# Three small edits to a fused state-space and expert-routing kernel on one core: when the log decays are split, one column of ones, and which engine adds the residual at the end

## The chip, the cores and the metric

One core of one Trainium2 chip runs the whole program. The metric is the device time in microseconds (us); before the change it is 856.48 us, the median of three runs (853.7 to 857.66).

## What is computed

The reference is a residual block with two halves, over 8 sequences of 1024 tokens with 128 features:

```python
x = x + _layernorm(_L0_attn_ref(_layernorm(x)))     # gated state-space mixer
x = x + _layernorm(_L0_ffn_ref(_layernorm(x)))      # 8 experts, the best 2 of each token
```

The parts that matter here are these:

```python
lcs = jnp.cumsum(dt_c * A, axis=1)                  # log decays, cumulated in a chunk
M = jnp.exp(jnp.where(mask, diff, -jnp.inf))        # diff: differences of log decays
G = jnp.einsum('blhn,bihn->bhli', C_c, B_c)
intra = jnp.einsum('bhli,bihp->blhp', M * G, x_c)
...
y = y * silu(z)
y = rmsnorm(y, w_norm_out)                          # needs the sum of squares of y
return residual + y @ w_out_proj
```

## The kernel before, in words

The 8192 tokens are 64 tiles of 128 tokens (t), and 16 groups of four tiles (g; the tile in its group is i). In the first stage all five engines run through the tiles in the order written out in `pe_body`, `act_body`, `dve_body` and `pool_body`. While group g is scanned, the projections of group g + 1 (called f, the "front") are made, a few at each i: h is turned at i = 0, dt and x at i = 0 and 1, B and C at i = 1, 2 and 3, z at i = 3. Engines meet only through semaphores, and each engine runs its own instructions in program order.

The log decays of group f go this way. At i = 2, TensorE makes them (`pe_front` "a", line 709) and VectorE cumulates them into `cs` (line 829). At i = 3, `dve_front` "parts" splits `cs` into a high and a low part in `csplit` (lines 837 and 840). SyncE waits for `part_ready` in `row_copies` and issues sixteen DMAs for the group, four for each tile: `parts<-csplit` (line 1755) and `rows<-csplit` (line 1758), a high and a low one of each. At the start of each tile of group f, `pe_decays` (line 873) waits until the four DMAs of its tile have landed, and multiplies `parts` with `rows`. ScalarE takes the exponential (`m`, line 972).

At i = 3 VectorE also has these to do: the copy of the second block of C out of PSUM (`dve_front` "c1", line 846), which frees a bank that the product z0 (lines 719 to 721) needs next; then the two products `mg` (`dve_scores`, line 1056), which the products of line 943 need; then the parts; then steps of the routing (lines 1298 to 1340); then y (lines 1068 to 1074) and the state (line 1086) of the tile.

The output projection of tile t - 1 is in `pe_out_tile`, which runs in the middle of tile t: four matmul records of line 929 for `y4 @ wo`, then `ysum @ ones` (line 931), which sums the squares over the partitions. `ones` is 128x128, so 128 equal columns come out. `act_out` (line 1005) reads columns 0 to 128 of the bank, of the sums the first alone. Behind `pe_out_tile` come, at i = 0 and i = 3, directly the 128x32 products of `pe_y` (lines 943 and 949). At i = 1 and i = 2, from g = 2 on, transposes and the routing logits (lines 1230 and 1243) stand between.

The second stage runs 91 units of 128 rows, each for one pair of experts (`experts`). A unit is loaded, turned (line 2093), multiplied up (2148) and down (2182, 2185), mixed on VectorE (`dve_mix`, lines 2227 to 2234), given coefficients (2247, 2253 to 2260), normed on ScalarE (`act_norm`, line 2266), and then GpSimd adds x (`pool_out`, line 2273) and scatters the finished rows with an indirect DMA (`pool_return`, line 2278). The loop of GpSimd does `pool_out(v)` and then `pool_return(v - 1)`, and at the end the return of unit 90. VectorE's loop ends with the last coefficients (line 2260).

Of the kernel before, what the change touches and what calls it, by code (L numbers as in the profile page):

```python
# [6 lines left out]
ALU = mybir.AluOpType  # L7
# [8 lines left out]
BATCH, SEQ, D = 8, 1024, 128  # L16
# [31 lines left out]
UNITS = (TOK + NPAIR * (P - 1)) // P  # L48
# [114 lines left out]
def attention(nc, buffers, xall, banks, hidden, w_norm_in, w_in, conv_w, conv_b, w_dt, b_dt, a_log,  # L163
              d_skip, w_norm_out, w_out, wg_d, w1_d, b1_d, b2_d, rows_d, pairs_d):

    def keep(name, shape, dt=F32):
        return nc.alloc_sbuf_tensor(name, shape, dt)
# [4 lines left out]
    def sig(name, per=1):  # L172
        return Signal(nc, name, per)

    PE, DVE, SE, PL = nc.tensor, nc.vector, nc.scalar, nc.gpsimd
# [3 lines left out]
    ones = keep("ones", [P, P])  # L179
# [9 lines left out]
    parts = keep("parts", [P, 2, 2, GT], F32R)  # L189
# [17 lines left out]
    ysum = keep("ysum", [P, P])  # L207
# [112 lines left out]
    oo_done = sig("out_projected")  # L320
# [488 lines left out]
    def dve_front(dve, f, par, fr, key, seq=0):  # L809
        if key == "h":  # L810
            dve.wait_ge(thi_ready.sem, thi_ready.of(f))
            if due(f - 1):
                dve.wait_ge(fr_done.sem, fr_done.of(f - 1, 16))
            DVE.tensor_tensor(tlo[:], fr.bank("h")[:], thi[:].bitcast(F32), ALU.subtract).then_inc(tlo_ready.sem, 1)  # L814
        if key in ("dt0", "dt1"):
            n = int(key[2])

            dve.wait_ge(dta_ready.sem, dta_ready.of(f, n + 1))

            if n == 0 and due(f - 1):  # L820
                dve.wait_ge(fr_done.sem, fdone(f - 1, "a"))
            DVE.tensor_scalar(dtv[:, n, :], fr.bank(key)[:], bdt[:, n:n + 1], 0.0, ALU.add, ALU.max
                              ).then_inc(dtv_ready.sem, 1)
        if key == "a":

            dve.wait_ge(fr_done.sem, fdone(f, "a"))
            if due(f - 1):
                dve.wait_ge(part_ready.sem, part_ready.of(f - 1))
            DVE.tensor_tensor_scan(cs[:], ones[:], fr.bank("a")[:, 0:P], 0.0, ALU.mult, ALU.add
                                   ).then_inc(scan_ready.sem, 1)  # L830
        if key == "parts":

            dve.wait_ge(scan_ready.sem, scan_ready.of(f))
            if due(f - 2):
                for i in range(TG):
                    dve.wait_ge(rows_ready[par][i], ROW_COPIES * seq)
            DVE.tensor_copy(csplit[:, par, 0, :], cs[:]).then_inc(part_ready.sem, 1)
            dve.wait_ge(part_ready.sem, part_ready.of(f, 1))

            DVE.tensor_tensor(csplit[:, par, 1, :], cs[:], csplit[:, par, 0, :].bitcast(F32), ALU.subtract  # L840
                              ).then_inc(part_ready.sem, 1)
        if key == "c1":
            dve.wait_ge(fr_done.sem, fdone(f, "c1"))
            if due(f - 2):
                dve.wait_ge(yy_done.sem, yy_done.of((f - 2) * TG + TG - 1))
            DVE.tensor_copy(ct[par][:, 1, :], fr.bank("c1")[:]).then_inc(ctd_ready.sem, 1)
# [72 lines left out]
    def pe_out_tile(pe, t, tp, last=False):  # L919
        pe.wait_ge(y4_ready.sem, y4_ready.of(t))  # L920
        pe.wait_ge(ysum_ready.sem, ysum_ready.of(t))
        if last:

            pe.wait_ge(state_ready.sem, state_ready.of(t))
        else:
            pe.wait_ge(btok_ready.sem, btok_ready.of(t + 1))
        bank = banks[7]
        for n in range(NB):
            PE.matmul(bank[:, 0:D], y4[:, n, :], wo[:, n, :], start=n == 0, stop=n == NB - 1)  # L929

        PE.matmul(bank[:, D:2 * D], ysum[:], ones[:], start=True, stop=True).then_inc(oo_done.sem, 1)

    def pe_y(pe, t, i, g, par, tp, first_tile):
        pe.wait_ge(xtok_ready.sem, xtok_ready.of(t))
# [567 lines left out]
    def dve_body(dve, t, i, g, f, par, tp, fr, dyn, norm, moe, seq, end_of_batch, begin, fu):  # L1502
        has_post = not (isinstance(g, int) and g == 0)
        fseq = seq if fu else seq + 1
        if f is not None and i == 0:
            dve_front(dve, f, fu, fr, "h")
        if f is not None and i == 1:
            dve_front(dve, f, fu, fr, "dt0")
            dve_front(dve, f, fu, fr, "dt1")
            dve_conv(dve, f, fu, range(0, 2))  # L1510
        if f is not None and i == 2:
            dve_conv(dve, f, fu, range(5, NB * KC))
        if f is not None and i == 3:
            dve_front(dve, f, fu, fr, "c1")
        dve_scores(dve, t, tp)
        if i == 0 and norm:
            dve_stats(dve, g + 2, dyn)
        if begin:
            dve_row_constants(dve, 1)
        if i == 0 and has_post and not (isinstance(g, int) and g == 1):  # L1520
            dve_post2(dve, g - 2, dyn)
        if f is not None and i == 1:
            dve_conv(dve, f, fu, range(2, 5))
        if i == 2 and has_post:
            dve_post1(dve, g - 1, 1 - par, dyn)
            dve_post1_stats(dve, g - 1)
        if f is not None and i == 3:
            dve_front(dve, f, fu, fr, "parts", fseq)
        for q in plan("stats", g, i):
            dve_route_stats(dve, q)  # L1530
        for q in plan("first", g, i):
            dve_route_first(dve, q)
        for q in plan("second", g, i):
            dve_route_second(dve, q)
        for q in plan("index", g, i):
            dve_route_index(dve, q)
        if moe and i in (1, 2):
            moe.dve_table(dve, 0, i - 1)
        if f is not None and i == 2:
            dve_front(dve, f, fu, fr, "a")  # L1540
        dve_y(dve, t, i, par, tp)
        dve_state(dve, t, tp, end_of_batch)
# [299 lines left out]
def experts(nc, buffers, xall, banks, att, rows_d, pairs_d, w2_d, out):  # L1842
# [4 lines left out]
    def sig(name, per=1):  # L1847
        return Signal(nc, "moe_" + name, per)

    PE, DVE, SE, PL = nc.tensor, nc.vector, nc.scalar, nc.gpsimd  # L1850
    IN, YR, HN, HT, HID, WR, QR = 24, 12, 6, 3, 3, 6, 3
# [55 lines left out]
    block_in = sb("block_in", [P, IN, ROW])  # L1907
# [4 lines left out]
    y = sb("y", [P, YR, D])  # L1912
# [31 lines left out]
    coef = sig("out_coefficients")  # L1944
    normed = sig("out_normed")
    added = sig("x_added")
    returned = [nc.alloc_semaphore(f"moe_rows_returned{n}") for n in range(YR)]

    def returns(slot, units):
# [291 lines left out]
    def dve_spread(dve, q):  # L2241
        m, w, c = quad_of(q)
        dve.wait_ge(stats.sem, stats.of(last_of(q)))
        dve.wait_ge(weight_sum.sem, weight_sum.of(q))
        if q >= QR:
            dve.wait_ge(normed.sem, normed.of(last_of(q - QR)))
        DVE.scalar_tensor_tensor(out=c[:, 0, :], in0=w[:, 3, :], scalar=LN_EPS, in1=m[:, :, 1], op0=ALU.mult,
                                 op1=ALU.add).then_inc(spread.sem, 1)
# [19 lines left out]

    rows_out = out.rearrange("b n d -> (b n) d")

    def pool_out(pl, u):
        pl.wait_ge(normed.sem, normed.of(u))
        PL.tensor_tensor(y[:, u % YR, :], y[:, u % YR, :], block_in[:, u % IN, 0:D], ALU.add).then_inc(added.sem, 1)  # L2273

    def pool_return(pl, u):
        pl.wait_ge(added.sem, added.of(u))
        pl.wait_ge(token_kept.sem, token_kept.of(quad_with(u)))
        PL.indirect_dma_start(rows_out, bass.IndirectOffsetOnAxis(token[:, u % IN:u % IN + 1], 0), y[:, u % YR, :], None,  # L2278
                              bounds_check=TOK - 1, oob_is_err=False).then_inc(returned[u % YR], 16)
# [64 lines left out]
    def vector_program(dve):  # L2344
        dve_skip(dve, 0)
        for u in range(UNITS + 4):
            if u < UNITS:
                att.dve_tail(dve, u)
            if u in (12, 13):
                dve_table(dve, 1, u - 12)  # L2350
            if u == 20:
                dve_skip(dve, 1)
            if u in COEF_AT:
                dve_coef(dve, COEF_AT[u])
            if u < UNITS and not by_act(u):
                dve_hidden(dve, u)
            if 2 <= u < UNITS + 2:
                dve_mix(dve, u - 2)
                if u - 2 in SPREAD_AT:
                    dve_spread(dve, SPREAD_AT[u - 2])  # L2360

    def gpsimd_program(pl):
        for u in range(UNITS + NORM_LAG):
            if u < UNITS:
                att.pool_tail(pl, u)
            if u in TOKENS_AT:
                pool_tokens(pl, TOKENS_AT[u])
                pool_share_sums(pl, TOKENS_AT[u])
            for v in normed_at(u):
                pool_out(pl, v)  # L2370
                if v:
                    pool_return(pl, v - 1)
        pool_return(pl, UNITS - 1)
# [36 lines left out]
```

## Time and profile before

| | |
|---|---|
| time, median of 3 runs | 856.48 us (853.7 to 857.66) |
| time of the profiled execution | 853.14 us |
| span, first to last instruction | 851.3 us |
| PE busy | 773.7 us (91%) |
| DVE busy | 687.8 us (81%) |
| ACT busy | 634.1 us (74%) |
| POOL busy | 478.7 us (56%) |
| mean granted clock of TensorE | 0.976 |

The span is that of the profiled execution; 1.84 us lie around it. The first stage ends some 615 us after the start. PE, DVE, ACT, POOL and SP are TensorE, VectorE, ScalarE, GpSimd and SyncE; PEld is TensorE's weight load, which runs beside its matmuls. Matmuls are pipelined and a record's end is modelled, so records of PE overlap: the distance between two starts tells more than one record's length. An fp32 matmul stands as two records.

### The profile page before, as it was taken

To read this page: it belongs to the slowest core of one execution; us is meant where nothing else is said; L and a number is where in the kernel's file an instruction comes from. 1 tells how busy PE (TensorE), PEld (TensorE's weight loads), DVE (VectorE), ACT (ScalarE), POOL (GpSimd) and SP (SyncE) were. 2 spreads that over 40 slices of the span, in tenths; PEclk is the share of its full clock that TensorE was granted. 3 is DMA by queue.
4 is the path that set the end of the run, shared out by engine and by line. 5 is a ranking of instruction groups with operands and counts; after the bars stand their busy time and mean duration, and the time that the engine had idled before them with its cause. 6 is when DMAs were issued, how large, how long until landed. Compare 5 with 4: busy or idle time off the path is not lost.

```text
span 851.3 us, 24780 instructions
## 1 busy us (share of the span) xinstructions
PE 773.7 (91%) x7882; PEld 672.3 (79%) x7882; DVE 687.8 (81%) x2236; ACT 634.1 (74%) x1575; POOL 478.7 (56%) x910
## 2 busy tenths in 40 slices
PE   4799999999999999999999999998798799999990
PEld 2587788778778788788878778886688799999990
DVE  6776787879889898898989889799778688888880
ACT  3787887888878788787888877875478577777770
POOL 7333352454546446464564546545556877777784
PEclk9999999999999999999999999999789999999995
DMA  6300000010102022030212000002165477666630
GB/s 182 66 2 6 4 5 6 14 28 18 49 11 63 14 69 74 26 98 13 28 46 71 13 12 14 12 8 66 39 176 142 133 199 186 180 184 184 183 99 0
DMA packets 61322, 57.96 MB, mean 68 GB/s; under 512 B 17863, under 2 KB 45021, under 8 KB 61195
## 3 DMA queue, kind: packets, MB, share of 16 engines
q1 hardware_dynamic: 56235, 47.80, 22.3%
q0 software_dynamic: 4960, 8.58, 3.1%
q8 instruction: 66, 1.08, 0.6%
q14 instruction: 61, 0.50, 0.2%
HBM read 44.14 MB, written 19.99 MB: 75 GB/s over the span
## 4 chain that ended last, share of the span: by engine, by line
PE 52%; POOL 15%; issue 15%; DMA 5%; SPq 5%; DVE 5%; ACT 2%; POOLq 1%; DVEq 0%; ACTq 0%
PE bank L886 7%; POOL out_dram L2278 6%; PE bank L719 6%; PE bank L960 5%; PE bank L721 5%; PE bank L720 5%; PE bank L873 4%; POOL moe_y L2273 4%; DMA rows<-csplit 3%; PE bank L943 3%; SPq L1755 2%; PE bank L929 2%; PE bank L904 2%; PE bank L949 2%; PE bank L897 2%
## 5 line engine op out<-in xcount | busy, mean ns | idle before, releaser
L1047 POOL TENSOR_TENSOR y<-y,zt 128x256 f32<-128x256 f32 x64 | 46.9, 734 | 178.9 <-DVE y L1074 177.3
L972 ACT ACTIVATE m<-bank 128x512 f32<-128x512 f32 x128 | 69.1, 592 | 59.0 <-PE bank L873 59.0
L1056 DVE TENSOR_TENSOR mg<-bank,m 128x512 f32<-128x512 f32 x128 | 82.3, 684 | 30.2 <-PE bank L886 29.6
L2185 PE MATMUL bank<-moe_w,moe_hid 128*128 x728 | 106.7, 277 | 0.0
L2278 POOL DMA_INDIRECT out_dram<-moe_y,moe_token x91 | 91.1, 1002 | 19.8 <-issue 10.9
L2148 PE MATMUL bank<-moe_h_turned,moe_w_now 128*128 128x128 f32 x728 | 99.5, 281 | 0.8 <-DMA moe_w_now<-pair_weights 0.7
L719 PE MATMUL bank<-thi,whi 128*128 128x512 f32 x224 | 96.0, 428 | 1.8 <-DVE tlo L814 1.8
L2185 PEld LDWEIGHTS bank<-moe_w,moe_hid 128*128 128x128 f32 x728 | 96.1, 193 | 0.1
L2148 PEld LDWEIGHTS bank<-moe_h_turned,moe_w_now 128*128 128x128 f32 x728 | 91.0, 197 | 1.8 <-issue 1.7
L720 PE MATMUL bank<-tlo,whi 128*128 128x512 f32 x224 | 89.4, 399 | 0.0
L721 PE MATMUL bank<-thi,wlo 128*128 128x512 f32 x224 | 89.4, 399 | 0.0
L2159 ACT ACTIVATE moe_hid<-bank,moe_w_now 128x128 f32<-128x128 f32 x212 | 60.4, 368 | 29.7 <-PE bank L2148 29.2
L886 PEld LDWEIGHTS bank<-ct,bt 64*128 64x128 f32 x1024 | 63.8, 192 | 23.4 <-issue 23.4
L1385 POOL DMA_INDIRECT pair_rows<-xall,row_index x64 | 67.3, 1052 | 25.8 <-issue 11.6
L886 PE MATMUL bank<-ct,bt 64*128 64x128 f32 x1024 | 76.1, 289 | 0.0
L960 PEld LDWEIGHTS bank<-xw,btok 128*128 128x128 f32 x512 | 62.8, 193 | 12.8 <-issue 12.8
L805 DVE SCALAR_TENSOR_TENSOR xt<-xraw,cw,xt 128x512 f32<-128x512 f32 x96 | 71.5, 796 | 0.5
L960 PE MATMUL bank<-xw,btok 128*128 128x64 f32 x512 | 71.6, 284 | 0.0
L1013 POOL TENSOR_TENSOR ysum<-y 128x128 f32<-128x128 f32 x64 | 29.7, 464 | 70.5 <-ACT y L997 70.5
L873 PE MATMUL bank<-rows,parts 128*128 128x512 f32 x128 | 46.6, 446 | 13.7 <-DMA rows<-csplit 13.7
L2227 DVE TENSOR_SCALAR moe_y<-bank,moe_shares 128x128 f32<-128x128 f32 x91 | 31.4, 345 | 27.1 <-PE bank L2185 27.0
L929 PEld LDWEIGHTS bank<-wo,y 128*128 128x128 f32 x256 | 37.7, 193 | 18.0 <-issue 13.9
(253 smaller groups left out, 2166.2 us busy)
## 6 DMA issues: line engine op xcount, KB each, us to landing
moe_w_now<-pair_weights SPq DMA_DIRECT2D x91, 259.0 KB, 2.9
moe_block_in<-pair_rows SPq DMA_DIRECT2D x91, 66.5 KB, 2.4
pair_weights<-in_L_ffn_W_dram SPq DMA_DIRECT2D x31, 128.0 KB
parts<-csplit SPq DMA_DIRECT2D x128, 8.0 KB
rows<-csplit SPq DMA_DIRECT2D x128, 4.0 KB
pair_rows<-spare_row SPq DMA_DIRECT2D x29, 66.5 KB
out_dram<-moe_y,moe_token POOLq DMA_INDIRECT x91, 3.3
pair_rows<-xall,row_index POOLq DMA_INDIRECT x64
```

The lines of the kernel that those rows point to most:

```text
L719: PE.matmul(bank[:], whi[:, w], thi[:], start=True, stop=False)
L720: PE.matmul(bank[:], whi[:, w], tlo[:], start=False, stop=False)
L721: mm = PE.matmul(bank[:], wlo[:, w], thi[:], start=False, stop=True)
L805: DVE.scalar_tensor_tensor(out=xt[par][:, n, :], in0=src, scalar=cw[:, n, k:k + 1], in1=xt[par][:, n, :], op0=ALU.mult, op1=ALU.add).then_ ...
L873: PE.matmul(banks[2 + b][:], parts[:, par, b, c], rows[par][:, :, at:at + HC], start=True, stop=True).then_inc(dd_done.sem, 1)
L886: mm = PE.matmul(banks[4 + q][:, col(j)], bt[par][half, j, col(i)], ct[par][half, j, col(i)], start=True, stop=True, skip_group_check=True)
L960: mm = PE.matmul(banks[7][:, col(j, 2 * HD)], btok[:, col(j)], xw[:, col(j, 2 * HD)], start=True, stop=True, skip_group_check=True)
L972: SE.activation(m[:, b, :, :].rearrange("p h l -> p (h l)"), banks[2 + b][:], ACT.Exp).then_inc(m_ready.sem, 1)
L1056: DVE.tensor_tensor(mg[:, heads, :].rearrange("p h (b l) -> p h b l", b=2), banks[4 + hf][:].rearrange("p (h b l) -> p h b l", h=HH, b=2), ...
L2148: mm = PE.matmul(up_at(u)[:, col(n)], w1c[:, u % WR, col(n)], ht[:, (u // 2) % HT, col(u % 2)], start=True, stop=True, skip_group_check=True)
L2185: mm = PE.matmul(o, hid[:, u % HID, k, n, :], w2[:, bass.ds(e, 1), n, :].rearrange("p o d -> p (o d)"), start=False, stop=n == FB - 1, ski ...
L2278: PL.indirect_dma_start(rows_out, bass.IndirectOffsetOnAxis(token[:, u % IN:u % IN + 1], 0), y[:, u % YR, :], None, bounds_check=TOK - 1, ...
```

## The change

1. The matmul with `ones` streams one column in place of 128.
2. VectorE splits the log decays ahead of the copy of C's second block, and no longer behind the two products `mg`.
3. The last five units' x (units 86 to 90) is added by VectorE, behind all its other work, and GpSimd issues their returns alone. They wait for a semaphore of their own, `added_last`.

```diff
-        PE.matmul(bank[:, D:2 * D], ysum[:], ones[:], start=True, stop=True).then_inc(oo_done.sem, 1)
+        PE.matmul(bank[:, D:D + 1], ysum[:], ones[:, 0:1], start=True, stop=True).then_inc(oo_done.sem, 1)
...
         if f is not None and i == 3:
+            dve_front(dve, f, fu, fr, "parts", fseq)
             dve_front(dve, f, fu, fr, "c1")
         dve_scores(dve, t, tp)
...
-        if f is not None and i == 3:
-            dve_front(dve, f, fu, fr, "parts", fseq)
...
+    added_last = sig("x_added_by_dve")
+    BY_DVE = UNITS - 5
...
+    def dve_out(dve, u):
+        dve.wait_ge(normed.sem, normed.of(u))
+        DVE.tensor_tensor(y[:, u % YR, :], y[:, u % YR, :], block_in[:, u % IN, 0:D], ALU.add
+                          ).then_inc(added_last.sem, 1)
...
     def pool_return(pl, u):
-        pl.wait_ge(added.sem, added.of(u))
+        if u < BY_DVE:
+            pl.wait_ge(added.sem, added.of(u))
+        else:
+            pl.wait_ge(added_last.sem, added_last.of(u - BY_DVE))
...
+        for u in range(BY_DVE, UNITS):
+            dve_out(dve, u)
...
             for v in normed_at(u):
-                pool_out(pl, v)
+                if v < BY_DVE:
+                    pool_out(pl, v)
                 if v:
                     pool_return(pl, v - 1)
```

## Rows read from the trace of the kernel before

**Rows 1.** Busy time by stretch: stretch, length, busy time, granted clock, DMA share, GB/s.
```profile
36.00:596.00 560.00, 537.33 (x5899) 447.26 (x5898) 476.98 (x1441) 444.27 (x991) 277.60 (x490) 1.00 0.12 29
...
617.00:829.00 212.00, 202.68 (x1759) 199.05 (x1758) 169.13 (x665) 158.41 (x515) 159.29 (x306) 0.98 0.63 167
```
**Rows 2.** Waits of PE, whole span: in total, times, the longest (us).
```profile
PE bank L873 <- DMA rows<-csplit: 13.7, 15, 1.6
```
**Rows 3.** Timeline, PE, at a boundary of groups: start, length, engine, line, [idle before].
```profile
395.48 0.61 PE L697 MATMUL bank<-ident,h 128*128 128x128 f32 x4
396.82 0.73 PE L873 MATMUL bank<-rows,parts 128*128 128x512 f32 x2 [0.73 <-DMA rows<-csplit]
```
**Rows 4.** Timeline, DVE, the i = 3 tile ahead of the same boundary.
```profile
389.67 0.69 DVE L846 COPY ct<-bank 128x512 f32<-128x512 f32 x1 [0.49 <-PE bank L721]
390.82 1.29 DVE L1056 TENSOR_TENSOR mg<-bank,m 128x512 f32<-128x512 f32 x2 [0.47 <-PE bank L886]
392.03 0.22 DVE L837 CAST csplit<-cs 128x128 fp32r<-128x128 f32 x1
392.28 0.29 DVE L840 TENSOR_TENSOR csplit<-cs,csplit 128x128 fp32r<-128x128 f32 x1
```
**Rows 5.** Timeline, PE, the same tile: the first matmul of z0.
```profile
391.28 0.48 PE L719 MATMUL bank<-thi,whi 128*128 128x512 f32 x1
```
**Rows 6.** Timeline, SP's queue: first and fourth of the next group's sixteen copies.
```profile
392.60 0.82 SPq L1755 DMA_DIRECT2D parts<-csplit  x1
...
394.99 0.66 SPq L1758 DMA_DIRECT2D rows<-csplit  x1
```
**Rows 7.** Timeline, POOL, the same tile.
```profile
388.73 0.73 POOL L1047 TENSOR_TENSOR y<-y,zt 128x256 f32<-128x256 f32 x1 [3.92 <-DVE y L1074]
...
392.11 1.01 POOL L1385 DMA_INDIRECT pair_rows<-xall,row_index  x1 [0.28 <-issue]
```
**Rows 8.** Timeline, an early group's i = 3 tile: DVE, and POOL beside it.
```profile
62.60 0.69 DVE L846 COPY ct<-bank 128x512 f32<-128x512 f32 x1 [1.34 <-PE bank L721]
...
64.96 0.48 DVE L837 CAST csplit<-cs 128x128 fp32r<-128x128 f32 x1
...
65.31 0.62 POOL L1031 TENSOR_TENSOR decayed<-state,edec 128x256 f32<-128x256 f32 x1
...
65.48 0.60 DVE L840 TENSOR_TENSOR csplit<-cs,csplit 128x128 fp32r<-128x128 f32 x1
```
**Rows 9.** Timeline, DVE and PE, behind the last boundary (group 14 to 15).
```profile
578.57 0.40 DVE L1068 TENSOR_TENSOR y<-bank,edec 128x256 f32<-128x256 f32 x1
...
582.29 0.68 PE L929 MATMUL bank<-wo,y 128*128 128x128 f32 x4 [0.89 <-ACT btok L984]
```
**Rows 10.** Groups by line, PEld: count | busy us, mean ns of one | idle before.
```profile
L931 PEld LDWEIGHTS bank<-ones,ysum 128*128 128x128 f32 x128 | 19.7, 194 | 0.0
```
**Rows 11.** Timeline, PEld: loads of line 931, then of line 943.
```profile
393.09 0.30 PEld L931 LDWEIGHTS bank<-ones,ysum 128*128 128x128 f32 x2
393.51 0.17 PEld L943 LDWEIGHTS bank<-mg,xtok 128*32 128x32 f32 x8
```
**Rows 12.** Timeline, PEld: matmuls of 8 columns (line 1243), then 128x32 ones.
```profile
127.01 0.97 PEld L1243 LDWEIGHTS bank<-wg_centred,mg 128*128 128x128 f32 x8
128.00 0.38 PEld L709 LDWEIGHTS bank<-dtv,hsum 128*32 128x32 f32 x16
```
**Rows 13.** Timeline, POOL, the end: the returns of units 84, 89 and 90.
```profile
831.84 0.99 POOL L2278 DMA_INDIRECT out_dram<-moe_y,moe_token  x1 [0.17 <-POOL moe_y L2273]
...
839.96 0.99 POOL L2278 DMA_INDIRECT out_dram<-moe_y,moe_token  x1 [0.17 <-POOL moe_y L2273]
841.25 0.98 POOL L2278 DMA_INDIRECT out_dram<-moe_y,moe_token  x1 [0.30 <-issue]
```
**Rows 14.** Timeline, the last records of DVE and of ACT.
```profile
831.50 0.20 DVE L2260 SCALAR_TENSOR_TENSOR moe_coefficients<-moe_mv,moe_coefficients 128x1 f32<-128x1 f32 x1 [0.43 <-ACT moe_coefficients L2255]
...
831.37 1.25 ACT L2266 ACTIVATE moe_y<-moe_y,moe_coefficients 128x128 f32<-128x128 f32 x3
```

## The prediction, made before the changed kernel ran

> **What bounds the kernel now.** I read the busy time by stretch first. Between 36 and 596 us PE is busy 537.33 of 560 us at the full granted clock, 2.4 GHz; in the second stage, 617 to 829 us, it is busy 202.68 of 212 [rows 1]. So both stages go at TensorE's pace, and what shortens PE's own chain there moves everything behind it. After 829 us PE has nothing left, and GpSimd alone finishes.
>
> Then the waits of PE. The largest is the one before line 873: 13.7 us in 15 waits, one at each boundary of groups, until `rows<-csplit` has landed [rows 2]. The timeline of a late boundary shows it: PE's transposes of h start at 395.48 and are over by 396.09, and the log decays start at 396.82, 0.73 us later [rows 3]. The longest of the 15 is 1.6 us.
>
> Next, who is late for that wait. On VectorE, `csplit` is finished at 392.28 + 0.29 = 392.57 [rows 4]. SP issues the first copy at 392.60 and the fourth from 394.99 to 395.65 [rows 6], and PE starts 1.17 us after that. So the four copies of the tile take 396.82 - 392.57 = 4.25 us from the end of `csplit`, and that is serial on SP's queue. Only an earlier `csplit` helps.
>
> **Part 1: the split ahead of C's copy.** VectorE idles 0.49 us before C's copy at 389.67, because it waits for the product c1 [rows 4]; in an early group it idles 1.34 us [rows 8]. The two splitting instructions start in this gap, at 389.18. They take 392.57 - 392.03 = 0.54 us where they stand now, beside an indirect DMA of GpSimd [rows 4, 7]. Beside a GpSimd addition they take (65.48 + 0.60) - 64.96 = 1.12 us [rows 8]. In the new place the gate of y runs on GpSimd until 389.46 [rows 7], so I take some 0.7 us, between the two: done at 389.9, some 2.7 us earlier than before. The wait needs 0.73 us, so it goes, with 1.9 us to spare. In early groups the gap is longer (1.34 us) and the split moves by 66.08 - (62.60 - 1.34 + 1.12) = 3.7 us, against 1.6 us at most.
>
> A rule of the Trainium skill speaks against this place (SBUF — State Buffer, Who interferes with whom): a VectorE instruction with two SBUF inputs contends with a GpSimd instruction that reads SBUF, and whichever issues second waits for the whole of the first. By it the split would stand until the gate is through and then run in 0.51 us, some 0.8 us in all in place of 0.7, and 13.1 us would stay the gain; the subtraction's 0.60 us beside GpSimd's addition against 0.29 us beside the indirect DMA agrees with the rule [rows 4, 7, 8].
>
> What is queued behind it. C's copy is 0.2 us later, and in the worst case 0.54 to 1.12 us of split less 0.49 us of gap is 0.63 us. `mg` hides that up to 0.47 us, the time that it waits for PE behind the copy now. The product z0, which needs the copy's bank, starts at 391.28, and the copy ends at 390.36 [rows 4, 5]: 0.92 us of cover. So up to 0.49 + 0.92 = 1.41 us of split cost nothing on PE; above it each us costs one, 15 times. SP's sixteen copies per group come forward by the same 2.7 us; they go out in the same order ahead of the same pair-weight copies. What of the routing and of y stands behind `mg` on VectorE gets 0.5 us earlier.
>
> What is late next at the boundary? ScalarE copies the turned h out ahead of `m`, which takes it about as long as PE needs for line 873, and `tlo` is wanted only for x0, behind the scores and turns. Thus the 14 boundaries to group 14 give back all of their 13.7 - 1.36 = 12.3 us. At the last one, before group 15 (1.36 us), VectorE is late instead: y starts at 578.57 at the end of a closed run of routing steps, and PE then waits 0.89 us for `btok` [rows 9]. There the gain is not the whole of the 1.36 us left but what leaves VectorE's run: the split, 0.54 to 1.12 us by the two places above; I take 0.8. Sum of part 1: 13.1 us; ends 0 and 13.7.
>
> **Part 2: one column of ones.** Both records of line 931 keep their weight loads, of 128x128 fp32. The trace has the case with few columns: line 1243, 8 columns, eight loads in 0.97 us at 0.19 us each [rows 10], so 0.78 / 7 = 0.11 us from one to the next [rows 12]. That is the spacing of the 128-column records too (0.30 - 0.19 = 0.11 us between the two loads of line 931 [rows 10, 11]). So where a 128x128 load follows, nothing is gained. But the 128x32 products don't load while the matmul before them streams: the last load of line 931 starts at 393.20 and the first of line 943 at 393.51, 0.31 us later [rows 11]; behind the 8-column records it is 127.79 to 128.00, 0.21 us [rows 12]. So the change gives 0.10 us where line 943 or 709 comes directly behind line 931: at i = 0 and i = 3 of groups 0 to 14 (29, as there is no tile before the first) and at i = 1 and 2 of groups 0 and 1 (4). 33 x 0.10 = 3.3 us. In the other tiles line 1230 or 1243 follows, and in group 15 PE waits for others. Ends: 0, and 64 x 0.11 = 7.0 us.
>
> **Part 3: the last five adds.** GpSimd goes from the return of unit 84 at 831.84 to that of unit 89 at 839.96 in five steps of 1.62 us, an add and a return each; unit 90's return, with no add between, follows in 1.29 us [rows 13]. Without adds 86 to 90 all six steps are of 1.29 us: the last return starts at 831.84 + 7.74 = 839.58 in place of 841.25, a gain of 1.7 us. VectorE's last instruction ends at 831.70 and the last norms at 832.62 [rows 14]; VectorE adds then at 0.29 us each, as `csplit`'s subtraction of the same size [rows 4], or at 0.60 us beside GpSimd [rows 8]: all five by 834.7 at the worst, and the first return of them is due at 834.4 (831.84 + 2 x 1.29), when its own add is some 2 us old. So no return waits for its add. Ends: 0, and 1.7.
>
> **The sum.** 13.1 + 3.3 + 1.7 = 18.1 us. The second stage keeps its length and moves forward. The profiled execution had 853.14 us (span 851.3, 1.84 around it), so 835.0; the median of the runs lies 3.3 us above it, at 856.48, so 838.4 by it. I say 838.
>
> **The rivals.**
> *A. Another wait takes half of the place of the one removed* (ScalarE's `m` behind the copy of h, or VectorE in the loaded tiles 1 to 3). Against it: PE is idle for 22.7 us of the stage's 560 [rows 1], and the 15 waits are 13.7 us of that [rows 2]. 6.6 + 3.3 + 1.7 = 11.6 us gained: 845.
> *B. Parts 2 and 3 give nothing*, as the drain or the issue is paid anyhow: 13.1 us, 843.
> *C. Matmuls are spaced by their columns*, so that line 931's pair, now 2 x 0.11 us, nearly vanishes everywhere: 64 x 0.20 = 12.8 us in place of 3.3, so 829. Line 1243 speaks against it: 8 columns, and still 0.11 us [rows 12]. The Trainium skill (TensorE: Matmul & The Clock Gate, Back-to-back issue gap) has the rule that leads there, a gap of N/2.4 + 2.5 ns between isolated matmuls.
> *D. The change doesn't do what it says:* the copies wait for something other than `csplit`, so that the 15 waits stay. 5 us gained: 851.5. Against it: SP issues 0.03 us after `csplit`.
> *E. Slower.* The split, now ahead of C's copy, holds VectorE for longer than the cover of 1.41 us (a wait for the copies of two groups before, or for GpSimd's port). Beyond it z0 and `mg` are late for PE at 15 boundaries: (x - 1.41) x 15 us lost against 18.1 gained, so it decides from x = 2.6 us; at 3.2 us it is 865. The longest pair in the trace is 1.12 us.
>
> **How the numbers follow.** Forecast 0.70; A 0.11, B 0.08, C 0.03, D 0.06, E 0.02. The range takes in the forecast with its bounds and A and B: the low end is 13.7 + 7.0 + 1.7 = 22.4 us off the lowest run's 853.7, so 831; the high end is A at 845 and up to 2 us of scatter of the runs, 847. About 0.5% (4.3 us) is what a measurement of this kernel can tell from no change. Faster by more than that: forecast, A, B, C and half of D (851.5 lies near that edge), 0.95; same 0.03; slower 0.02.
>
> **What would show it.** In the changed kernel's trace: line 837 directly behind line 1086 and ahead of line 846; no wait of PE before line 873 (right), or one of 0.3 us and more (A or D); C's copy 0 to 0.6 us later than c1's end and no wait before z0 (if there is one, E); 0.21 us from the last load of line 931 to line 943's first, and 0.11 us between loads (0.31: B; far under 0.11: C); a spacing of 1.29 us between the last six returns, and five adds on VectorE of 0.3 to 0.6 us that end by 834.7 less the 16.4 us of parts 1 and 2. The forecast is wrong if ScalarE or VectorE were as near the bound as PE in the first stage, which would leave PE's new waits at other lines.

## The result and the profile after

The changed kernel takes 834.17 us, the median of 4 runs (831.71 to 836.05), against 857.02 us for the kernel before on the same chip (4 runs, 853.7 to 857.66): a ratio of 0.9739 with an interval of 0.970 to 0.9778, or 22.9 us less (19 to 26). The forecast was 18.1 us less. The profiled execution had 835.43 us against 853.14 before, 17.7 us less.

The busy time of the whole span, from the profile page of the changed kernel:

```profile
PE 769.0 (92%) x7882; PEld 675.8 (81%) x7882; DVE 692.5 (83%) x2241; ACT 632.0 (76%) x1575; POOL 479.7 (58%) x905
```

The work is the same and the span is 18.2 us shorter, 833.1 us. Behind the first change of a line the line numbers are shifted by 1 to 9: the copies of the parts are now lines 1754 and 1757, the last coefficient 2261, GpSimd's add 2279, VectorE's 2274 and the return 2287.

The large wait of [rows 2] has left the top of PE's waits: line 873 now waits 1.1 us in 2 waits, 0.9 us of it at the start of the kernel. The head of that list, changed kernel (in total, times, the longest, us):

```profile
PE bank L2094 <- ACT moe_h L2084: 9.9, 10, 4.1
PE bank L617 <- POOL hmask L498: 6.5, 1, 6.5
PE bank L697 <- ACT h L686: 3.9, 1, 3.9
PE bank L929 <- issue: 3.2, 11, 0.3
PE bank L929 <- ACT btok L984: 2.8, 4, 0.9
PE bank L1230 <- ACT bt L760: 2.7, 13, 0.2
```

The first one stood at 9.2 us before and lies in the second stage; the next two are the start of the kernel. Line 1230 waits 0.2 us in each group for ScalarE: the one place where something else now comes a little late.

VectorE in the i = 3 tile, timeline of the changed kernel (start, length, engine, line, [idle before]); it answers to [rows 4]:

```profile
374.21 0.60 DVE L1086 TENSOR_TENSOR state<-bank,decayed 64x128 f32<-64x128 f32 x2
374.85 0.35 DVE L837 CAST csplit<-cs 128x128 fp32r<-128x128 f32 x1
375.23 0.29 DVE L840 TENSOR_TENSOR csplit<-cs,csplit 128x128 fp32r<-128x128 f32 x1
375.55 0.69 DVE L846 COPY ct<-bank 128x512 f32<-128x512 f32 x1
376.49 1.29 DVE L1056 TENSOR_TENSOR mg<-bank,m 128x512 f32<-128x512 f32 x2 [0.25 <-issue]
```

GpSimd and SP beside it, and PE's first matmul of z0:

```profile
374.38 0.73 POOL L1047 TENSOR_TENSOR y<-y,zt 128x256 f32<-128x256 f32 x1 [3.92 <-DVE y L1074]
```
```profile
375.55 0.82 SPq L1754 DMA_DIRECT2D parts<-csplit  x1
```
```profile
376.94 0.48 PE L719 MATMUL bank<-thi,whi 128*128 128x512 f32 x1
```

The gate on GpSimd (line 1047) serves as the common mark: it stood at 388.73 before [rows 7], so this tile lies 14.35 us earlier. The split ends at 375.52; by the same mark it ended at 392.57 - 14.35 = 378.22. It is 2.70 us earlier and took 0.67 us. C's copy starts at 375.55 in place of 389.67 - 14.35 = 375.32, so 0.23 us later. `mg` still idles 0.25 us, and z0 starts at 376.94 in place of 391.28 - 14.35 = 376.93, so at the same time: the cover held.

PE and PEld at the boundary behind it (answers to [rows 3] and [rows 11]):

```profile
381.04 0.61 PE L697 MATMUL bank<-ident,h 128*128 128x128 f32 x4
381.40 0.70 PE L873 MATMUL bank<-rows,parts 128*128 128x512 f32 x2
```
```profile
378.75 0.30 PEld L931 LDWEIGHTS bank<-ones,ysum 128*128 128x128 f32 x2
379.07 0.39 PEld L943 LDWEIGHTS bank<-mg,xtok 128*32 128x32 f32 x16
```

Line 873 starts 0.36 us after line 697, where it was 1.34 us: 0.98 us gained, and not the 0.73 us that the row showed as idle. The last load of line 931 (378.86) is now 0.21 us ahead of line 943's first, where it was 0.31 us.

GpSimd and VectorE at the end (answers to [rows 13] and [rows 14]):

```profile
815.41 0.99 POOL L2287 DMA_INDIRECT out_dram<-moe_y,moe_token  x1 [0.17 <-POOL moe_y L2279]
816.71 0.97 POOL L2287 DMA_INDIRECT out_dram<-moe_y,moe_token  x1 [0.30 <-DVE moe_y L2274]
...
823.10 0.97 POOL L2287 DMA_INDIRECT out_dram<-moe_y,moe_token  x1 [0.30 <-issue]
```
```profile
815.06 0.21 DVE L2261 SCALAR_TENSOR_TENSOR moe_coefficients<-moe_mv,moe_coefficients 128x1 f32<-128x1 f32 x1 [0.43 <-ACT moe_coefficients L2256]
815.19 1.31 DVE L2274 TENSOR_TENSOR moe_y<-moe_y,moe_block_in 128x128 f32<-128x128 f32 x5
```

The six steps from the return of unit 84 to that of unit 90 take 7.69 us, 1.28 us each; they took 841.25 - 831.84 = 9.41 us. The five adds on VectorE take 1.31 us together and end at 816.5.

### The profile page after: what moved, and what is told of

Read it like the earlier page. It is cut to its first block, busy times and chain, and to the rows that moved or that the text cites. A ratio compares the mean times of both kernels' runs of the same rounds, so it can differ in the third digit from the quotient of the medians.

```text
span 833.1 us, 24780 instructions
## 1 busy us (share of the span) xinstructions
PE 769.0 (92%) x7882; PEld 675.8 (81%) x7882; DVE 692.5 (83%) x2241; ACT 632.0 (76%) x1575; POOL 479.7 (58%) x905
## 3 DMA queue, kind: packets, MB, share of 16 engines
q0 software_dynamic: 4960, 8.58, 3.0%
## 4 chain that ended last, share of the span: by engine, by line
PE 74%; issue 6%; DVE 5%; ACT 5%; POOL 4%; SPq 4%; DMA 1%; POOLq 0%; ACTq 0%; DVEq 0%
PE bank L2149 9%; PE bank L2186 8%; PE bank L886 8%; PE bank L960 7%; PE bank L719 5%; PE bank L721 5%; PE bank L720 5%; PE bank L943 4%; PE bank L873 4%; PE bank L904 3%; PE bank L949 3%; PE bank L929 3%; PE bank L897 3%; PE bank L2183 2%; PE bank L709 2%
## 5 line engine op out<-in xcount | busy, mean ns | idle before, releaser
L1056 DVE TENSOR_TENSOR mg<-bank,m 128x512 f32<-128x512 f32 x128 | 82.3, 684 | 17.2 <-PE bank L886 7.3
L2183 PE MATMUL bank<-ident,moe_w_now 128*128 128x128 f32 x182 | 50.0, 274 | 1.1 <-DVE moe_y L2230 1.0
```

The lines of the kernel that those rows point to most:

```text
L1056: DVE.tensor_tensor(mg[:, heads, :].rearrange("p h (b l) -> p h b l", b=2), banks[4 + hf][:].rearrange("p (h b l) -> p h b l", h=HH, b=2), ...
```

## The experiments

What was to be settled: the runs gained 2 to 5 us more than the forecast. Either the boundary wait is worth more than its recorded idle time (0.98 us at a late boundary), or the column or the adds give more than I had given them. Theory 1 in the expectations is the first of these, with the column at 0.10 us a place and with GpSimd's own work as the bound of the tail; theories 3 and 4 came up on the way. By the "tail" I mean what is left after the last coefficients.

For all runs I use one measure that the scatter of the kernel's start doesn't touch: the time from PE's third turn of h (line 697, group 2's) to its last, 13 distances of groups, and from the last turn to the end of the span (the last part, from here on). The 13 distances hold 13 of the 15 boundary waits; those before groups 14 and 15 lie in the last part. Both are differences of starts read from PE's timeline of each kernel, in us; in the last column is one late distance.

| kernel, profiled execution | 13 distances | last turn to end | late distance |
|---|---|---|---|
| before | 472.36 | 310.51 | 36.41 |
| before, again | 472.87 | 310.19 | 36.41 |
| column alone | 476.17 | 311.89 | 36.30 |
| adds alone | 474.37 | 308.94 | 36.41 |
| split alone | 457.49 | 310.16 | 35.44 |
| split and adds | 457.51 | 308.45 | 35.44 |
| column ahead of `y4 @ wo` | 457.51 | 309.17 | 35.44 |
| changed, 64 columns | 455.93 | 310.09 | 35.32 |
| changed, split behind C's copy | 454.88 | 309.81 | 35.23 |
| changed, first profile | 454.63 | 311.18 | 35.22 |
| changed, beside its parts | 454.58 | 308.64 | 35.22 |
| changed, once more | 454.51 | 308.48 | 35.23 |
| changed, more adds on VectorE | 454.28 | 309.71 | 35.24 |
| changed, less lag | 454.55 | 309.21 | 35.23 |

**The split alone.** The kernel before with one edit:

```diff
         if f is not None and i == 3:
+            dve_front(dve, f, fu, fr, "parts", fseq)
             dve_front(dve, f, fu, fr, "c1")
...
-        if f is not None and i == 3:
-            dve_front(dve, f, fu, fr, "parts", fseq)
```

> The kernel before with the split of the log decays ahead of C's copy, and nothing else of the change. Theory 1 (the wait at a boundary was longer than PE's record of it: the weight load of line 873 stood for 0.97 us where the matmul's idle time says 0.73): a late group is 0.98 us shorter, and the time falls by 16.5 to 17 us, to about 0.980 of before. Theory 2 (the 0.73 us on record was the whole wait, and what was gained beyond the forecast is scatter of the executions or belongs to the other parts): a late group is 0.73 us shorter and the time falls by 13 us, 0.985.

Measured: 837.76 us (5 runs) against 855.33 (23 runs), a ratio of 0.9796 (0.9775 to 0.9817): 17.6 us less. Late groups are 35.44 us long in place of 36.41: 0.97 us in each. The 13 distances shrink by 14.9 us, 1.14 us each. So part 1 is the bulk of the gain, and its boundaries were priced too low. The last part hardly shrinks: 310.16 us against 310.51 and 310.19.

**The column alone.**

```diff
-        PE.matmul(bank[:, D:2 * D], ysum[:], ones[:], start=True, stop=True).then_inc(oo_done.sem, 1)
+        PE.matmul(bank[:, D:D + 1], ysum[:], ones[:, 0:1], start=True, stop=True).then_inc(oo_done.sem, 1)
```

> The kernel before with one column of ones in place of 128, and nothing else. Theory 1: only the stream of the last matmul ahead of a change of tiling is saved, 0.10 us in 33 tiles, so 3.3 to 3.6 us (0.996); a late group is 0.20 us shorter. Theory 2 (the columns shorten every tile, which would hold part of what was gained beyond the forecast): 7 us (0.992), a late group 0.4 us shorter.

Measured: 856.88 us (12 runs), a ratio of 1.001 (0.9979 to 1.0041): no change that could be measured, where 3.3 us less was expected. PE's waits of this kernel say where a part of it went:

```profile
PE bank L873 <- DMA rows<-csplit: 17.9, 16, 2.0
```

It was 13.7 us in 15 waits [rows 2]. The sixteenth, of 2.0 us, is at the start of the kernel; the 15 at the boundaries are 15.9 us, and a late one is 0.1 us longer. What PE wins at i = 3 it waits for at the boundary, since `rows<-csplit` lands when it did. A late group is 36.30 us, 0.1 us less and not 0.2. In this profile the granted clock also fell to half three times between 70 and 260 us, each time behind a boundary wait; more on that below. The clock is the other part: these 12 runs had a mean granted clock of 0.957 to 0.972 (0.966 on average), against 0.967 to 0.976 (0.972) for the kernel before beside them, and their times go with it: the six at 0.966 and below took 858.1 to 863.2 us, the six at 0.968 to 0.972 852.0 to 855.7 us. The kernel before had eleven runs at 0.968 to 0.972, with 855.2 to 860.8 us. So at like clock a gain shows, and the lower clock hides it in the median.

**The adds alone.** The kernel before with `dve_out`, `added_last` and `BY_DVE = UNITS - 5`.

> The kernel before with VectorE adding x for the last five units, and nothing else. Theory: six steps of 1.28 us from the return of unit 84 to that of unit 90 in place of 9.41 us, so 1.7 us (0.998); the first stage keeps its times. Rival: the end of the program hides it (the landing of an earlier return decides), 0 us.

Measured: 853.40 us (12 runs), a ratio of 0.9975 (0.996 to 0.9991): 1.9 to 2.1 us less than 855.33, beside 1.7 forecast. From the last turn to the end it has 308.94 us against 310.51 and 310.19 in the two profiles of before.

**The changed kernel beside its parts.**

> The changed kernel once more, beside its three parts. Theory 1: the parts add up, 16.7 + 3.4 + 1.7 = 21.8 us, about 835 at a before of 857 (0.9745), and how often TensorE's granted clock falls to half in group 15 and behind it moves single executions by some 2 to 3 us. Theory 2 (the forecast's sum was right and the first measurement lucky): 18 us, 0.979.

Measured: 835.17 us (5 runs), a ratio of 0.9757 (0.9734 to 0.9781), 20.2 us less. The three parts alone give 17.6 + 0 + 1.9 = 19.5 us; the sum is about the whole.

**The column once the split is early.** The changed kernel with 128 columns of ones again.

```diff
-        PE.matmul(bank[:, D:D + 1], ysum[:], ones[:, 0:1], start=True, stop=True).then_inc(oo_done.sem, 1)
+        PE.matmul(bank[:, D:2 * D], ysum[:], ones[:], start=True, stop=True).then_inc(oo_done.sem, 1)
```

> The changed kernel, with 128 columns of ones again: the early split and VectorE's adds alone. Theory 1 (with the early split, the column gives 0.10 us at both i = 0 and i = 3, 0.21 us in a group, since the row wait no longer swallows what i = 3 wins): groups of 35.44 us, 3.1 to 3.3 us more than the changed kernel (838 to 839). Theory 2 (the column gives nothing on this chip; what the changed kernel gains beyond the early split is the adds alone): within 1 us of the changed kernel.

> The changed kernel itself, beside the others: 832 to 836 us, late groups of 35.2 us, last six returns 1.28 us apart. It is here to see how much its single executions differ, and whether TensorE's granted clock falls to half between 564 and 604 us in this profile (3 us more from the last turn of h to the end where it does: 311.2 us; 308.6 where it does not).

Measured: 834.96 us (6 runs, 834.13 to 836.48), a ratio of 0.9763 (0.9736 to 0.9789), and 833.89 us (6 runs, 831.65 to 836.56), 0.9751 (0.972 to 0.9783). By the runs the column is worth 1.1 us and not the 3.1 to 3.3 us expected; their scatter doesn't tell it from nothing or from 3 us. The traces do: late groups of 35.44 against 35.22 to 35.23 us in every one of them, and 457.51 against 454.51 us for the 13 distances. So the column gives 3.0 us of PE's time there, 0.21 us a group at two places, as forecast. Each of the two places is 0.10 us.

Sorted by their mean granted clock, the runs show it too. The six runs with 128 columns had a mean clock of 0.973 to 0.978, the six of the changed kernel 0.965 to 0.976. Where the clocks are alike, the 3 us are there: the four runs of the changed kernel at 0.973 and more, in all comparisons, took 831.65 to 832.21 us, the six with 128 columns 834.13 to 836.48 us. So with one column, here as in the column alone, the mean clock was some 0.006 lower, and that took back most of what the column gave in the medians. Why it was lower, no run shows.

**Half of the columns.**

```diff
-        PE.matmul(bank[:, D:D + 1], ysum[:], ones[:, 0:1], start=True, stop=True).then_inc(oo_done.sem, 1)
+        PE.matmul(bank[:, D:D + 64], ysum[:], ones[:, 0:64], start=True, stop=True).then_inc(oo_done.sem, 1)
```

> The changed kernel with 64 columns of ones in place of one. Theory 1 (the next load of another shape waits for the streaming of the last record, at 2.4 columns a ns, beside a constant part): 64 columns take half of the 0.10 us, so the gap to line 943 is 0.25 to 0.27 us and late groups are 35.32 us, between 35.22 (one column) and 35.44 (128). Rival (there is a threshold, or the gap depends on whether the record is full): 35.22 or 35.44 us.

Measured: 836.26 us in one run, late groups of 35.32 us, and the loads, from PEld's timeline:

```profile
380.50 0.30 PEld L931 LDWEIGHTS bank<-ones,ysum 128*128 128x128 f32 x2
380.87 0.39 PEld L943 LDWEIGHTS bank<-mg,xtok 128*32 128x32 f32 x16
```

The last load of line 931 starts at 380.61, so the gap is 0.26 us, between 0.21 and 0.31. The wait of the 128x32 load grows evenly with the columns of the matmul ahead of it, some 0.8 ns a column (0.10 us for 127), on top of 0.21 us. The Trainium skill (TensorE: Matmul & The Clock Gate, Back-to-back issue gap) prices a column at 1/2.4 ns, which for 127 columns is an estimate of 53 ns; this fp32 record shows twice that.

**One column, but not last.**

```diff
+        PE.matmul(bank[:, D:D + 1], ysum[:], ones[:, 0:1], start=True, stop=True, skip_group_check=True)
         for n in range(NB):
-            PE.matmul(bank[:, 0:D], y4[:, n, :], wo[:, n, :], start=n == 0, stop=n == NB - 1)
...
-        PE.matmul(bank[:, D:D + 1], ysum[:], ones[:, 0:1], start=True, stop=True).then_inc(oo_done.sem, 1)
```

> The changed kernel, with the matmul of one column ahead of the two of the output projection, so that one of 128 columns stands directly ahead of line 943's 128x32 products again. Theory 1 (a 128x32 load waits until the matmul before it has streamed, 128 columns or one): from the last 128x128 load to the first of line 943 0.31 us again in place of 0.21, at i = 0 and i = 3, so late groups of 35.43 us in place of 35.22. Rival (the gain of one column is its streaming time wherever it stands, or what is gained at line 943 came from elsewhere): 35.22 us stay.

Measured: 837.92 us in one run, late groups of 35.44 us, the 13 distances 457.51 us: to the hundredth the kernel with 128 columns. The column's gain is not its own streaming time; it exists only where the next load is of another shape.

**Another place for the split.**

```diff
         if f is not None and i == 3:
-            dve_front(dve, f, fu, fr, "parts", fseq)
             dve_front(dve, f, fu, fr, "c1")
+            dve_front(dve, f, fu, fr, "parts", fseq)
```

> The changed kernel, with the two splitting instructions one step later: behind C's copy and still ahead of the two products mg. Theory 1 (the wait before line 873 is worth 0.98 us at a late boundary, as the weight load's idle shows, and any place of the split that is earlier by more than that removes it): the split then ends some 1.7 us earlier than before in place of 2.7, the wait stays gone, mg is 0.54 us later behind 0.47 us of cover, so the distance of the late groups stays at 35.2 us and the time within 1 us of the changed kernel (834 to 836). Theory 2 (the order of ahead of C's copy matters, since mg and what is behind it become late for PE): groups 35.3 to 35.7 us and 1 to 7 us more than the changed kernel.

Measured: 834.27 us (4 runs), a ratio of 0.9756 (0.972 to 0.9792), and late groups of 35.23 us. VectorE's timeline:

```profile
376.14 0.69 DVE L846 COPY ct<-bank 128x512 f32<-128x512 f32 x1 [0.52 <-PE bank L721]
376.86 0.23 DVE L837 CAST csplit<-cs 128x128 fp32r<-128x128 f32 x1
377.12 0.29 DVE L840 TENSOR_TENSOR csplit<-cs,csplit 128x128 fp32r<-128x128 f32 x1
377.33 1.28 DVE L1056 TENSOR_TENSOR mg<-bank,m 128x512 f32<-128x512 f32 x2
```

The split ends 377.41 - 376.14 = 1.27 us after the start of C's copy, where it ended 2.90 us after it [rows 4]: 1.6 us earlier, and that is enough. What counts at a late boundary is to be earlier by more than 0.98 us, not the place ahead of the copy; of the 2.7 us of the change 1.7 lie unused at a late boundary.

**More adds on VectorE.** `BY_DVE = UNITS - 16`, each add in VectorE's loop one step behind its norm:

```diff
-        for u in range(BY_DVE, UNITS):
-            dve_out(dve, u)
+            for v in normed_at(u - 1) if u else ():
+                if v >= BY_DVE:
+                    dve_out(dve, v)
+        for step in range(UNITS + 3, UNITS + NORM_LAG):
+            for v in normed_at(step):
+                dve_out(dve, v)
```

> The changed kernel, with VectorE adding x in the last 16 units in place of the last five; units 75 to 87 inside its loop, three after it. Theory 1 (GpSimd issues a return each 1.29 us without an add and each 1.62 us with one, and is some units late when the last coefficients come): 11 further steps shorten by 0.33 us, so GpSimd has caught up by 3.6 us at most; the last return is then bound by the last norms of ScalarE and the last add. Last return some 2 to 3.6 us earlier than in the changed kernel, 831 to 833 us by the median. Rival (VectorE has no room in its loop for 0.26 us more in each unit, or its coefficients come later and so the norms): last return no earlier or later, 835 to 838.

Measured: 834.96 us (6 runs), a ratio of 0.9766 (0.9735 to 0.9798): no gain where 2 to 3.6 us were expected, and my theory of the tail fell. GpSimd's timeline in that kernel, near the end:

```profile
799.92 0.97 POOL L2287 DMA_INDIRECT out_dram<-moe_y,moe_token  x1 [1.02 <-DVE moe_y L2274]
...
804.22 0.97 POOL L2287 DMA_INDIRECT out_dram<-moe_y,moe_token  x1 [0.83 <-DVE moe_y L2274]
...
812.23 1.09 POOL L2287 DMA_INDIRECT out_dram<-moe_y,moe_token  x1 [0.59 <-issue]
...
821.32 0.97 POOL L2287 DMA_INDIRECT out_dram<-moe_y,moe_token  x1 [0.30 <-issue]
```

GpSimd had caught up and stood idle for finished rows at 799, 803 and 807 us, and yet seven returns were left behind the one at 812.23. So the rows of the last units come in a burst; I put that down to their norms, which lag six or seven units behind, and the next kernel tries it. From the last coefficient (812.74) to the last return it is 8.58 us, no less than the 8.0 us (815.06 to 823.10) of the changed kernel.

**Less lag.** As the last kernel, and with the coefficients in pairs from unit 72 on and the norms five steps behind from there:

```diff
-    FINE = UNITS // 4 * 4 - 4
+    FINE = UNITS // 4 * 4 - 16
...
-        return range(max(0, step - NORM_LAG + (step > FINE + 5)), min(UNITS, step - NORM_LAG + 1 + (step >= FINE + 5)))
+        return range(max(0, step - NORM_LAG + 2 * (step > FINE + 5)), min(UNITS, step - NORM_LAG + 1 + 2 * (step >= FINE + 5)))
```

> As the kernel in which VectorE adds x for the last 16 units, and beside that the coefficients are made in pairs of units from unit 72 on (before from 84) and the norms come five steps behind a unit's start from there, in place of seven and then six. In the former kernel GpSimd stood idle at each other unit (0.7 to 1.9 us before the returns of units 75 to 83, waiting for VectorE's add), and yet seven returns of 1.28 us were left at 812.2 us, as the norms of the last units come together. Theory 3 (the tail is bound by how late the norms come, not by what GpSimd does for each): rows are finished one to two steps earlier, so one or two fewer returns are left behind the last coefficient: from the last coefficient of VectorE to the last return 6.7 us in place of 8.0, or 5.4; 1.3 to 2.6 us less than the changed kernel, 831 to 833 us by the median. Theory 1 kept (it is GpSimd's work that bounds): no less than 8.0 us, and the time of the changed kernel or up to 1 us more, from the further coefficient steps.

Measured: 831.05 us (5 runs, 830.40 to 833.92), a ratio of 0.9715 (0.9688 to 0.9742). Its last coefficient and last return:

```profile
816.21 0.16 DVE L2261 SCALAR_TENSOR_TENSOR moe_coefficients<-moe_mv,moe_coefficients 128x1 f32<-128x1 f32 x1 [0.68 <-ACT moe_coefficients L2256]
```
```profile
821.56 0.97 POOL L2287 DMA_INDIRECT out_dram<-moe_y,moe_token  x1 [0.30 <-issue]
```

That is 5.35 us, as theory 3 had it for two returns fewer. But the last coefficient itself comes later: 207.0 us after VectorE's first mix (line 2228), where it is 206.3 to 206.4 us in the three profiles of the changed kernel. From the first mix to the last return it is 212.4 us, against 214.3, 214.4 and 214.5 us there, but 213.0 us with the split behind C's copy and 213.1 us with the split and the adds, whose tail is the changed kernel's. Between 640 and 670 us the mean granted clock was 0.94 in the three profiles of 212.4, 213.0 and 213.1 us, and 0.89 in the other three. Against its like in clock the gain is thus 0.6 to 0.7 us and not 2, and the last part of the table, 309.21 us, is no shorter than 308.48. The interval of the runs and those of the changed kernel (0.970 to 0.9783) overlap. So the returns left at the end are fewer by this edit, and whether the kernel is faster isn't shown.

**Before, once more.** In the profile of the adds alone one distance is 38.80 us where before has 36.85. The boundary and the clock there, PE's timeline and the busy time by stretch (stretch, length, busy time of PE, PEld, DVE, ACT and POOL, granted clock, DMA share, GB/s):

```profile
249.98 0.61 PE L697 MATMUL bank<-ident,h 128*128 128x128 f32 x4
252.21 1.22 PE L873 MATMUL bank<-rows,parts 128*128 128x512 f32 x2 [1.62 <-DMA rows<-csplit]
```
```profile
251.00:252.00 1.00, 0.00 (x0) 0.00 (x0) 0.69 (x1) 0.22 (x1) 0.37 (x1) 1.00 0.05 11
252.00:253.00 1.00, 0.80 (x2) 0.50 (x2) 0.00 (x0) 0.00 (x0) 0.00 (x0) 0.57 0.04 8
253.00:254.00 1.00, 1.00 (x8) 0.64 (x8) 0.00 (x0) 0.96 (x2) 0.00 (x0) 0.50 0.04 9
```

PE stood idle for 1.62 us, and then its clock was at half, 1.2 GHz, until some 255.5 us; the distance became 1.95 us longer than in the first profile of before. The column alone had this at three boundaries, which with its longer waits made its 13 distances 3.8 us longer than before's.

> The kernel before itself, profiled once more. Theory 4: a wait of 1.1 to 2 us at the boundary ahead of the seventh full group can be followed by a fall of the granted clock to half, for 3 to 4 us, which costs about 2 us; the profiled execution of before on which the forecast rested had none, the profiles of the adds alone and of the column alone had it, and no profile with the early split has it. By it the kernel before shows such falls in many executions: this profile has one behind a boundary between 60 and 300 us with a chance of 2 in 3, its seventh distance between turns of h is then 38.8 to 39.1 us, and its span lies 2 us over the 851.3 us. Rival (the falls belong to those two edits, not to the late split): all distances as in the first profile, 36.85 us for the seventh, and no fall between 45 and 560 us.

Measured: 854.40 us in one run, span 852.5 us, the 13 distances 472.87 us, the seventh full group 37.35 us, and no fall between 40 and 600 us. The expected fall did not come. Two of the four profiles with the late split have such falls and none of the ten with the early split, but neither profile of the kernel before has one. Whether the kernel before loses time in this way in other executions stays open, and so does what makes the clock fall behind one such wait and not behind another of the same length: at the same boundary this profile waited 1.62 us too. The accounts below, of the traces, don't need it.

## Why the prediction was right, and where it was off

**Part 1, the mechanism: right.** The split runs where it was put, 2.70 us earlier (2.7 forecast), in 0.67 us (0.7); C's copy is 0.23 us later (0.2); z0 is not later at all. The Trainium skill (SBUF — State Buffer, Who interferes with whom) has it that a VectorE instruction with two SBUF inputs contends with a GpSimd instruction that reads SBUF. The new place doesn't test that: GpSimd's gate ends at 375.11, and the two-input subtraction starts at 375.23 and takes 0.29 us, as in each of the 15 groups. What took longer beside the gate is the one-input cast, 0.35 us against 0.22 us [rows 4]. In the early group of [rows 8], which the prediction called an agreement, a whole wait would have been 65.93 - 65.48 = 0.45 us and then 0.29 us, 0.74 in all; the subtraction took 0.60 us, so it was slowed, but by less than the whole.

**Part 1, its size: the term that was mis-sized.** I took 12.3 us for 14 boundaries from the idle time of PE, 0.88 us each. The 13 distances shrank by 14.9 us, 1.14 us each. PE's records end late by their model: the four of line 697 are drawn until 396.09, but PEld was through earlier and waited 0.97 us. These rows of before had the right sum, the first from the waits of PEld, the second the last boundary in its timeline:

```profile
PEld bank L873 <- DMA rows<-csplit: 17.2, 15, 1.8
```
```profile
578.40 0.30 PEld L873 LDWEIGHTS bank<-rows,parts 128*128 128x128 f32 x2 [1.50 <-DMA rows<-csplit]
```

Without the last boundary that is 17.2 - 1.5 = 15.7 us, 3.4 more than I took. Of it 0.81 us is the boundary before group 14, and the 14.9 us left are what the 13 distances gave.

**Part 1, the last part: too much.** Here lie the boundary before group 14, the last one, which I gave 0.8 us, and the start of the second stage, which I let move forward unchanged. PE did enter group 15 earlier. The last boundary, before and with the split alone:

```profile
578.41 0.73 PE L873 MATMUL bank<-rows,parts 128*128 128x512 f32 x2 [1.36 <-DMA rows<-csplit]
```
```profile
561.94 0.71 PE L873 MATMUL bank<-rows,parts 128*128 128x512 f32 x2
```

That is 578.41 - 540.79 = 37.62 us behind the last turn of h, and then 561.94 - 526.74 = 35.20 us: 2.4 us won by the two boundaries. But VectorE's first mix comes only 0.4 to 0.8 us earlier behind that turn (84.55 us; 85.35 and 84.93 in the two profiles of before), and the whole last part is 0.0 to 0.35 us shorter. So most of the gain of two boundaries was spent ahead of the second stage. What took it isn't shown: in before the chain there runs over GpSimd's `pair_rows` and the loads of the experts' weights, with the split alone mostly over PE and ScalarE. Nor did the second stage keep its length: from the first mix to the last coefficient the changed kernel has 206.3 to 206.4 us, before 205.4 to 205.5.

**What that makes of the sum.** For the 13 distances the working comes to 11.8 us of boundaries (13.7 - 1.36 less the 0.57 before group 14, by PE) and 28 places of 0.10 us, 14.6 us; the changed kernel gained 17.8 us. For the last part it comes to 0.6 + 0.8 + 0.2 + 1.7 = 3.3 us; it gained 1.5 to 2.0 us in the two later profiles of the changed kernel; the first is told below. The two misses have opposite signs. That the total of 18.1 us lies near the 20.2, 21.7 and 22.9 us of the runs' three comparisons is in part luck.

**Part 2: right in the mechanism and in the place.** 0.31 us became 0.21 us, loads of one shape stay 0.11 us apart, and 13 groups gave 2.9 to 3.0 us. What I had not said: by itself the edit shortens a late group by only half of that, since what it wins at i = 3 turns into a longer wait for the rows, and the runs with it had a lower clock, so that their median shows nothing of it. I costed the parts as if they added up in any order, and didn't reckon with the clock.

**Part 3: right in the size.** Six steps of 1.28 us, 1.72 us gained beside 1.7, the five adds 0.26 us apart. That GpSimd is behind with its own work holds for these six steps alone: with 16 adds moved, nothing more was gained.

**The rivals.** A: line 1230 waits 0.2 us in 13 groups, and no more took the place of the wait in the 13 distances; in the last part most of the gain of two boundaries was lost again, as A has it. B: the adds alone gave 1.9 to 2.1 us, and the column 3.0 us of PE's time behind the early split; only in the runs of the column alone was it so. C: one column ahead of `y4 @ wo` gives nothing, so spacing doesn't go by columns where the shapes are equal. D and E: the copies follow `csplit` in 0.03 us, and C's copy and z0 had their cover.

**Single executions.** The first two profiles differ by 18.2 us in span, nearly what I had forecast, and that is chance: 1.14 us less up to the third turn of h, 17.73 less in the 13 distances, and 0.67 us more from the last turn to the end, in place of some 2 us less. Between 560 and 625 us the mean granted clock was 0.79 in that profile, and 0.84 in the other two profiles of the changed kernel, whose last part is 308.64 and 308.48 us. The clock fell to half there in all three, for 27 us in the first and 20.5 us in the others, so the expectation that a fall in this stretch brings 311.2 us was wrong as put; what fits is how long it lasted.

## What to carry to other kernels

Price a wait of PE ahead of a matmul by the idle time of the weight loads, or by the distance between starts, not by the idle time between matmul records, whose modelled ends cover part of it. What PE gains just ahead of a wait for a DMA is swallowed by that wait: remove the wait first, and then look at what small edits on PE are worth. Compare runs at like granted clock when an edit is worth less than their scatter. Before an engine at the end is relieved of work, see whether it is behind with its own work or is waiting for rows that come in a burst.

## What the runs showed of the hardware beyond that

A 128x32 fp32 load behind 128x128 fp32 matmuls starts 0.21, 0.26 and 0.31 us after the last load, for 1, 64 and 128 columns. GpSimd's indirect DMAs of 128 rows go out every 1.28 us back to back: 0.97 us and 0.30 us between. VectorE's additions of 128x128 fp32 follow each other every 0.26 us beside them (records of 0.28 us), where GpSimd's own take 0.40 to 0.49 us.

The mean granted clock of an execution moved between 0.957 and 0.978 over these kernels. With one column in place of 128 it was 0.966 against 0.972 in the kernel before, and 0.970 against 0.976 behind the early split with the adds; the cause stays open.
